# Routed decoder block: the first main expert slot closed after tile 14, the second slot's rows chosen from two loads, and the second expert's weights loaded behind those row loads

**Trace summary.** One profiled execution on the slowest core, in us unless ns is written; L12 is line 12 of the kernel. 1 busy time (PEld: TensorE's weight loads), 2 busy tenths in 40 slices (PEclk: granted clock), 3 DMA queues, 4 the chain that ended last, 5 costly groups with the idle time before them and its releaser, 6 DMA issues.

```text
span 652.8 us, 15278 instructions
## 1 busy us (share of the span) xinstructions
PE 594.6 (91%) x4551; PEld 504.2 (77%) x4552; DVE 452.8 (69%) x948; ACT 375.2 (57%) x858; POOL 285.7 (44%) x274
## 2 busy tenths in 40 slices
PE   3999999999999999999979973999999999999990
PEld 2777787788887787888857542899999999999980
DVE  4666899998999989989999984253535454435330
ACT  4666788877888778877788862241514332424210
POOL 1222133322334333335664563274756574738331
PEclk9999999999999999999989986999999999999995
DMA  8700110111111121111144145565656584744422
GB/s 320 293 2 1 33 66 35 49 50 65 42 58 50 50 92 76 50 50 66 35 134 131 49 117 140 193 151 141 149 148 147 139 217 75 211 87 80 80 49 32
DMA packets 26767, 64.50 MB, mean 99 GB/s; under 512 B 5328, under 2 KB 5328, under 8 KB 24656
## 3 DMA queue, kind: packets, MB, share of 16 engines
q1 hardware_dynamic: 17328, 44.19, 19.5%
q0 software_dynamic: 9392, 19.70, 16.2%
HBM read 45.24 MB, written 18.78 MB: 98 GB/s over the span
## 4 chain that ended last, share of the span: by engine, by line
PE 85%; DVE 4%; issue 3%; DMA 3%; ACT 2%; POOL 1%; SPq 0%; ACTq 0%; POOLq 0%; DVEq 0%
PE qk_ps L548 12%; PE qk_ps L550 11%; PE qk_ps L549 11%; PE t L554 7%; PE att L635 5%; PE vp L548 4%; PE vp L550 4%; PE vp L549 4%; PE att L549 4%; PE att L548 3%; PE att L550 3%; PE att L640 3%; PE att L627 3%; PE qk_ps L554 2%; PE att L646 2%
## 5 line engine op out<-in xcount | busy, mean ns | idle before, releaser
L548 PE MATMUL qk_ps<-wbig,xnT_hi 128*128 (+2 forms) x400 | 146.3, 366 | 11.1 <-issue 4.8
L550 PE MATMUL qk_ps<-wbig,xnT_lo 128*128 (+2 forms) x400 | 139.6, 349 | 0.0
L549 PE MATMUL qk_ps<-wbig,xnT_hi 128*128 (+2 forms) x400 | 139.6, 349 | 0.0
L548 PEld LDWEIGHTS qk_ps<-wbig,xnT_hi 128*128 128x128 f32 x400 | 76.4, 191 | 18.6 <-issue 14.6
L550 PEld LDWEIGHTS qk_ps<-wbig,xnT_lo 128*128 128x128 f32 x400 | 76.2, 190 | 5.8
L549 PEld LDWEIGHTS qk_ps<-wbig,xnT_hi 128*128 128x128 f32 x400 | 76.5, 191 | 4.1
L262 POOL TENSOR_TENSOR yT<-num,rden 128x512 f32<-128x512 f32 x16 | 21.2, 1322 | 125.0 <-issue 111.0
L919 ACT ACTIVATE scratch<-att,nb 128x128 f32<-128x128 f32 x256 | 73.4, 393 | 2.1 <-DVE nb L1310 1.9
L1124 ACT ACTIVATE kA<-qk_ps 128x352 f32<-128x352 f32 x34 | 15.8, 464 | 89.5 <-PE qk_ps L550 89.5
L1633 DVE TENSOR_TENSOR qT<-qk_ps,kA 128x352 f32<-128x352 f32 x34 | 17.8, 525 | 68.2 <-ACT kA L1124 68.2
L924 ACT ACTIVATE scratch<-att 128x512 f32<-128x512 f32 x64 | 38.1, 595 | 31.7 <-PE att L635 31.0
(11 more groups left out here) (201 smaller groups left out, 1499.1 us busy)
## 6 DMA issues: line engine op xcount, KB each, us to landing
wraw<-w_moe SPq DMA_DIRECT2D x16, 1088.0 KB, 5.2
vT<-ctxT SPq DMA_DIRECT2D x16, 256.0 KB, 2.6
ctx_rows<-ctx SPq DMA_DIRECT2D x16, 256.0 KB, 3.1
y_out<-xres SPq DMA_DIRECT2D x16, 256.0 KB, 2.1
x3n_rows<-x3n SPq DMA_DIRECT2D x16, 256.0 KB, 2.0
xres<-x SPq DMA_DIRECT2D x2, 1536.0 KB, 13.9
scratch<-w_qkv SPq DMA_DIRECT2D x4, 512.0 KB, 7.5
scratch<-w_qkv SPq DMA_DIRECT2D x1, 1024.0 KB, 10.6
```

The costliest lines, as they stand in the source:

```text
L548: pe.matmul(dst, hi[:, k, :], w_hi, start=first, stop=False)
L549: pe.matmul(dst, hi[:, k, :], w_lo, start=False, stop=False)
L550: return pe.matmul(dst, lo[:, k, :], w_hi, start=False, stop=last)
```

**Starting point.**

| what | value |
|---|---|
| measured, median of 3 (lowest to highest) | 657.46 us (654.84 to 658.86) |
| profiled execution, its time; its span | 654.49 us; 652.8 us |
| TensorE busy, share of the span | 91% |
| VectorE, ScalarE, GpSimd busy | 69%, 57%, 44% |
| granted clock, 370 to 380, 380 to 390, 390 to 400, 400 to 410, 410 to 420 us | 1.00, 0.82, 0.67, 0.66, 1.00 |
| TensorE busy in the same stretches of 10 us | 8.12, 6.97, 3.01, 6.88, 8.76 us |
| last write of tile 15's entries issued | 389.40 us |
| expert 0's rows read back, issued by SyncE | 391.55 us |
| the two halves of expert 1's weights, issued | 384.22 and 393.04 us |
| last product of slot 0's gate and up starts | 409.25 us |
| slot 1's first product; slot 2's first product | 412.44; 419.21 us |
| one slot in the loop | about 6.68 us (slot transposes at 425.69, 432.37, 439.04 us) |
| first split of expert 2's weights in the loop | 427.03 us, in the pass of slot 2's down projection |

**Computes.**

```python
x = x + attn(layernorm(x), w_qkv, w_proj)              # 16 heads, rope, softmax
x = x + wkv(w, u, layernorm(x), ctx_2048)              # scan over 128 steps
xn = layernorm(x)
scores = einsum('btd,ed->bte', xn, Wg)
topk_s, topk_i = top_k(scores, 2)
probs = softmax(topk_s)
for e in range(8):
    h = silu(xn @ W1[e].T) * (xn @ W2[e].T)
    y += w[..., e:e + 1] * (h @ W3[e].T)               # w: probs scattered to the two experts
x = x + y
```

**Change tried.** The count of expert 0's rows is taken a second time, after tile 14, and the rows are padded to four full slots (`fuller`), so that main slot 0 holds nothing of tile 15. Its ids are read by a load of their own (`main_rows`), behind tile 14's entries, and its gather is issued ahead of tile 15's entries. The rest of expert 0's rows and the first slot of the next expert are read by two loads; VectorE chooses the second slot's ids from the two. Both halves of expert 1's weights are issued behind those loads and the next expert's rows. The split of the second half, and its remainders, move into the prologue of the slot loop, and ScalarE takes slot 0's rows ahead of the first half's split.

```diff
@@ -32,7 +32,7 @@
 
 
 CONSTS = [("ident", P), ("cosq", HD), ("sinq", HD), ("cos", HD), ("sin", HD), ("iota", NS), ("tri", P), ("ones", P), ("thr", 128),
-          ("base", 8), ("full", 8), ("entry", 64)]
+          ("base", 8), ("full", 8), ("fuller", 8), ("entry", 64)]
 
 
 def wait_prev(eng, sem, n):
@@ -101,6 +101,8 @@
         tab = sb("tab", [P, 2, NS], I32)
         tokens = sb("tokens", [P, NS + 16, 2])
         begins = sb("begins", [P, E], I32)
+        other_row = sb("other_row", [P, 1, 2])
+        choice = sb("choice", [P, 2])
         nslot = sb("nslot", [P, 1], I32)
         idg = sb("idg", [P, 3], U32)
         first = sb("first", [P, EARLY, 2])
@@ -197,10 +199,12 @@
                         work(i - stage)
                 body(i, at)
 
-        def slots(eng, body):
+        def slots(eng, body, between=None):
 
             n = eng.value_load(nslot[0:1, 0:1], min_val=E - 3, max_val=NS - 4) + (EARLY + 3)
             body(EARLY + 1, True, False, False)
+            if between:
+                between()
             body(EARLY + 2, True, True, True)
             with eng.Fori(EARLY + 3, n) as k:
                 body(k, True, True, True)
@@ -286,8 +290,8 @@
                 g = pick_of[e]
                 if e == 0:
                     pool.wait_ge(s["table_in"], 16)
-                if e == 11:
-                    pool.wait_ge(s["first_in"], 16)
+                if e == 11 or e == B - 1:
+                    pool.wait_ge(s["first_in"], 16 if e == 11 else 32)
                 pool.wait_ge(s["dest_ok"], g + 1)
                 pool.wait_ge(s["wt_ok"], 2 * g + 2)
                 for k in range(2):
@@ -341,9 +345,9 @@
                 nc.gpsimd.indirect_dma_start(xn[:], None, x3_dram, bass.IndirectOffsetOnAxis(ap=idg[:, 0:1], axis=0)).then_inc(s["m_xg"], 16)
 
             def first_gather():
-                pool.wait_ge(s["x3_out"], 16 * B)
+                pool.wait_ge(s["x3_out"], 16 * (B - 1))
                 pool.wait_ge(s["m_idg"], 1)
-                pool.wait_ge(s["m_xT"], 1)
+                pool.wait_ge(s["m_xT"], 3)
                 gather()
 
             def second_gather():
@@ -406,12 +410,12 @@
             scatter_early(0)
             enter(13)
             enter(14)
+            first_gather()
             enter(15)
             scatter_early(1)
-            first_gather()
-            scatter_early(2)
             second_gather()
             third_gather()
+            scatter_early(2)
             pool.wait_ge(s["x2_out"], 16 * 11)
             pool.wait_ge(s["x2_late"], 16 * (B - 11))
             pool.wait_ge(s["spare_out"], 32)
@@ -474,20 +478,22 @@
                 sp.wait_ge(s["entry_out"], 32 * 11)
                 sp.dma_start(first[:], slot_rows[:, 0:EARLY]).then_inc(s["first_in"], 16)
 
+            def main_rows():
+                sp.wait_ge(s["entry_out"], 32 * (B - 1))
+                sp.wait_ge(s["zero_ok"], 1)
+                sp.dma_start(tokens[:, 0:1, :], slot_rows[:, EARLY:EARLY + 1, :]).then_inc(s["first_in"], 16)
+
             def slot_rows_in(e):
 
                 if e == 0:
                     sp.wait_ge(s["entry_out"], 32 * B)
-                    sp.wait_ge(s["zero_ok"], 1)
-                    a = 0
+                    sp.dma_start(tokens[:, 1:B - EARLY, :], slot_rows[:, EARLY + 1:B, :]).then_inc(s["tokens_in"], 16)
+                    sp.dma_start(other_row[:], slot_rows[:, B:B + 1, :]).then_inc(s["tokens_in"], 16)
                 else:
                     sp.wait_ge(s["begins_ok"], 1)
-                    sp.wait_ge(s["tokens_in"], 16 * e)
+                    sp.wait_ge(s["tokens_in"], 16 * (e + 1))
                     a = sp.value_load(begins[0:1, e:e + 1], min_val=1, max_val=NS - 1)
-                n = B - EARLY if e < 1 else B
-                c = 16 * e + B - n
-                into = tokens[:, 0:n, :] if e == 0 else tokens[:, bass.ds(a, n), :]
-                sp.dma_start(into, slot_rows[:, c:c + n, :]).then_inc(s["tokens_in"], 16)
+                    sp.dma_start(tokens[:, bass.ds(a, B), :], slot_rows[:, 16 * e:16 * e + B, :]).then_inc(s["tokens_in"], 16)
 
             def ctx_in(c):
                 wait_prev(sp, s["qv_ok"], c)
@@ -529,10 +535,12 @@
             x3_to_rows(14)
             x2_to_out(15)
             x3_to_rows(15)
+            main_rows()
+            slot_rows_in(0)
+            slot_rows_in(1)
             load_second(0)
-            slot_rows_in(0)
             load_second(1)
-            for e in range(1, E):
+            for e in range(2, E):
                 slot_rows_in(e)
             for e in range(2, E):
                 for half in range(2):
@@ -687,9 +695,11 @@
                 n = b - a
                 pe.wait_ge(s["picked_ok"], g + 1)
                 pe.wait_ge(s["run_ok"], b)
+                if a == B - 1:
+                    pe.wait_ge(s["raise_ok"], 2)
                 wait_prev(pe, s["sc_ok"], len(gated))
                 wait_prev(pe, s["place_ok"], g)
-                wait_prev(pe, s["short_ok"], len(counted))
+                wait_prev(pe, s["short_ok"], 2 * len(counted))
                 pe.matmul(att[:, 2, E:E + n * E], at["tri"], picked[:, 0:n, :].rearrange("p b e -> p (b e)"), start=True, stop=False)
                 pe.matmul(att[:, 2, E:E + n * E], at["ones"], before[:, g % 2, 0:n, :].rearrange("p b e -> p (b e)"),
                           start=False, stop=True).then_inc(s["rk_ps"], 1)
@@ -749,8 +759,8 @@
                 at(0, proj_v)
             schedule(body, B)
 
-            def count_picks():
-                pe.wait_ge(s["run_ok"], 12)
+            def count_picks(tiles):
+                pe.wait_ge(s["run_ok"], tiles + 1)
                 pe.wait_ge(s["pt_ok"], 4 * B - 1)
                 pe.wait_ge(s["sc_ok"], len(gated))
                 pe.wait_ge(s["place_ok"], len(ranked))
@@ -867,7 +877,7 @@
             turn_y(13)
             gate(12)
             early_x(0)
-            count_picks()
+            count_picks(11)
             turn_kn(14)
             early_gate_up(0)
             early_x(1)
@@ -887,6 +897,7 @@
             gate(14)
             turn_y(15)
             rank(5)
+            count_picks(B - 1)
             early_down(1)
             turn_x3(15)
             gate(15)
@@ -1181,16 +1192,18 @@
             odds(6)
             early_weigh(1)
             early_hhi(2)
+            moe(EARLY, True, False, False)
             split_hi(1, 0)
             split_hi(1, 1)
+            moe(EARLY + 1, False, True, False)
             early_weigh(2)
-            moe(EARLY, True, False, False)
-            split_hi(1, 2)
-            split_hi(1, 3)
-            moe(EARLY + 1, False, True, False)
             act.wait_ge(s["tab_set"], 1)
 
-            slots(act, moe)
+            def last_pieces():
+                split_hi(1, 2)
+                split_hi(1, 3)
+
+            slots(act, moe, last_pieces)
 
         @block.vector
         def _(dve):
@@ -1251,8 +1264,8 @@
             def count(g):
                 a, b = picks[g]
                 dve.wait_ge(s["picked_ok"], g + 1)
-                if a == 11:
-                    dve.wait_ge(s["raise_ok"], 1)
+                if a >= 11 and g % 2 == 0:
+                    dve.wait_ge(s["raise_ok"], 1 if a == 11 else 2)
                 for e in range(a, b):
                     dve.wait_ge(s["run_ok"], e + 1)
                     later = before[:, g % 2, e - a + 1, :] if e + 1 < b else before[:, (g + 1) % 2, 0, :]
@@ -1533,13 +1546,13 @@
                 at(3, gaps)
             schedule(body, B + 1)
 
-            def fill_up():
-
-                dve.wait_ge(s["cnt_ps"], 1)
-                v.tensor_tensor(short[:], at["full"], att[:, 2, 48:48 + E], ALU.subtract).then_inc(s["short_ok"], 1)
-                dve.wait_ge(s["short_ok"], 1)
+            def fill_up(r, goal):
+
+                dve.wait_ge(s["cnt_ps"], r + 1)
+                v.tensor_tensor(short[:], at[goal], att[:, 2, 48:48 + E], ALU.subtract).then_inc(s["short_ok"], 1)
+                dve.wait_ge(s["short_ok"], 2 * r + 1)
                 v.tensor_scalar(short[:], short[:], 0.0, 1.0 / P, ALU.max, ALU.mult).then_inc(s["short_ok"], 1)
-                dve.wait_ge(s["short_ok"], 2)
+                dve.wait_ge(s["short_ok"], 2 * r + 2)
                 v.tensor_tensor(before[:, 0, 0, :], before[:, 0, 0, :], short[:], ALU.add).then_inc(s["raise_ok"], 1)
 
             def early_ids():
@@ -1575,7 +1588,7 @@
                 then(v.tensor_reduce(es, sc, AX_X, ALU.add))
 
             def first_id():
-                dve.wait_ge(s["tokens_in"], 16)
+                dve.wait_ge(s["first_in"], 32)
                 v.tensor_copy(idg[:, 0:1], tokens[:, 0, 0:1]).then_inc(s["m_idg"], 1)
 
             def slot_table():
@@ -1604,11 +1617,14 @@
                 v.memset(hold[:], 0.0).then_inc(s["tab_set"], 1)
 
             def second_id():
+
                 dve.wait_ge(s["tokens_in"], 32)
```

(25 more changed lines are left out.)

**Estimate beforehand.** The prediction took the hand-over from tiles to slots as the bound: 6 us won at slot 0 given back, 1.3 us lost at the third gather, about 1 us to the lower clock, sum +2 us; 659.0 us, range 653.0 to 663.5.

**After the run.** The kernel now needs 1.7% more time.

The changed kernel takes 667.11 us (median; 665.88 to 668.86) against 656.15 us; the ratio is 1.0168 with a 95% interval of 1.0125 to 1.0211. It is slower by 1.7%, outside the range of the prediction. The profiled execution has a span of 664.7 us where the kernel before had 652.8 us.

What follows compares the result with a forecast made beforehand.

Steps and rivals of the forecast that it cites:

- Where the change acts, and no slot more: Hand-over from tiles to slots: TensorE idles 8.35 us for slot 0's rows; padding should add no slot, expert 0 already taking two.
- Slot 0's gain: Slot 0's gather at 391.7, transpose at 395.3, end of its gate and up near 403, 6 us earlier, then given back.
- The wait for the count: Second count waits for tile 14's places at 380.26; the down projection behind it, begun at 378.36 before, starts some 2 us later.
- Slot 1's start: Slot 2's ids read behind the weights: third gather from 406.24 to about 409.5, landing near 413, 1.3 us lost.
- its way to clearly slower: Expert 1's weights and the ids land 3 us later still, slots 1 and 2 run at the low clock: 665 us.
- What follows slot 1: From slot 1 on the kernel is bound by its own matmuls; slot 1 may start at the lower clock, about 1 us more.

**Why the prediction was wrong.**

The main cause of the 1.7%: the change wins slot 0 by making everything that hangs on tile 15's entries later, and on these entries hang the ids of slots 1 and 2, the weights of expert 1 and, behind six more row loads, those of expert 2. The last entry went out at 397.50 instead of 389.40 us. Writing the entries ahead of the first gather again, with all else as changed, took the kernel from 667.1 to 662.0 us, the most of any single edit. The late weights then meet row gathers that were free before: expert 1's meet slot 1's, for which TensorE waits 6.06 us, and expert 2's meet slot 4's. The second meeting, added to the kernel before by itself, cost 4.6 us (0.70%, interval 0.41 to 0.99); no run has the first one alone. The changed kernel's trace runs 1.0 us late already at tile 14's transpose, ahead of the hand-over; differences below are counted from that transpose.

- **Where the change acts, and no slot more: right.** The gain and the loss lie between tile 14's transpose and slot 5's; from there to the end both kernels need 221 us, and as many scatter-adds of main slots run as before, 33.
- **Slot 0's gain: right in kind, mis-sized.** The forecast put the first gather at 391.7 and slot 0's transpose at 395.3 us; they came at 394.93 and 398.43. The wait for the second count was foreseen (1.56 us), but the down projection behind it took 4.33 us instead of 2.82. The granted clock was 0.75 in the 10 us around it (0.82 before), and the transposes ahead of that wait already ran slower (1.12 instead of 0.66 us), so the wait is not what lowered it. The ids of slot 0 had landed at 390.5, but VectorE copied them only at 394.0, behind the placing of tile 15 and the count of slots in its program. Slot 0's transpose came 3.9 us earlier than before, not 6.
- **The wait for the count: a cost, not the main one.** With the count moved behind the down projection the kernel took 663.9 us, 3 us less in medians of four whose intervals overlap. With the entries already ahead of the gather the same edit gave nothing more (661.9 against 662.0 us). In the four traces with the count ahead of the down projection tile 15's transpose came 11.7 to 12.2 us behind tile 14's, in the five with the second count behind it 9.2 to 10.9, and in the two without a second count 8.4 and 10.6: how much of the 3 us is the count and how much the clock stays open.
- **Slot 1's start: the chain was right, its size and one member were not.** The prediction had the chain of entries, row loads, weights and slot 2's ids, and put slot 2's transpose 1.3 us later; it came 5.6 us later. The error grew along the chain: the first gather 3.2 us late by the trace's own time; the second row load 3.85 us instead of under 2; the weights issued at 405.3 instead of 400.4. Left out was slot 1's own gather, issued beside those weights: it took 7.7 us instead of 3.6. That slot 2's ids end last, and not the SiLU behind the weights' split, was shown: with the SiLU 6.7 us earlier slot 2's transpose did not move (44.1 us behind tile 14's, against 43.9), after a wait for slot 2's rows. With the weight loads back in their old places it moved 4.0 us forward, and with the entries first 3.4. The prediction named this path as its way to clearly slower (weights and ids 3 us later still, two slots at the low clock, 665 us) and gave more than 1% slower a chance of 0.10. Two of its sums are off by about half a microsecond, which changes nothing: 405.6 + 2.1 + 1.3 is 409.0 and not 409.4, and 2 us on 657.46 is 659.5 and not 659.0.
- **What follows slot 1: the step that failed outright.** The forecast held the kernel to be bound by its own matmuls from slot 1 on; it gave the lower clock 1 us and let the loop run as before. From slot 2's to slot 5's transpose the changed kernel needs 25.61 us instead of 20.53, 5.1 us more: 1.5 us in the pass behind the long wait, whose first dozen products start 0.29 us apart instead of 0.16 (TensorE at 1.2 instead of 2.4 GHz); 1.6 in the next, of which 1.37 is the wait for slot 4's rows; and 2.0 in the third, again at the lower clock. The prediction followed the weights of expert 1 down SyncE's queue and stopped there. By the traces' own times expert 1's row load goes out 10.4 us later than before (404.86 instead of 394.49); behind it stand six more row loads, 18.1 us together, and then the weights of expert 2, 11.4 us later (425.43 instead of 414.05), which puts a 2.2 MB load on the gather that was free before.
- **The meeting of transfers is the cause of that part.** Added alone to the kernel before it cost 4.6 us. With the count, the entries and the weights all put back in their old order, the kernel was still 0.92% slower and showed this meeting (the gather 8.3 us instead of 3.5). Holding back one half of expert 2's weights there fits: the pass went from 9.32 to 6.72 us and the kernel to 0.58% slower, though these intervals overlap, and the other half also went out later in that trace. The Trainium skill, page "DMA: Bandwidth & Descriptors", section "Queues, rings and completion order", says that each DMA engine takes the queues that have work for it in turn, packet by packet. The trace agrees in part: with the three orders put back, from 427.5 to 430.5 us 97 packets of GpSimd's queue move beside 99 of SyncE's. But GpSimd's queue moved nothing for the first 3.9 us after that gather's issue at 423.11, and in the changed kernel nothing from 428.0 to 432.0, while the weights moved 1.7 MB; in the kernel before, where the weights' packets had not begun, a gather issued at 413.13 had packets moving by 415.0. So some 2 us, about half of the delay, is a late start, and why the first packets come so late is not shown.
- **What stays open.** 0.58% is left with the three orders put back and half of expert 2's weights held back. Part of it is that half, which then comes late (passes of 7.41 and 7.03 us). Another part may be that tile 15's entries were late there too, 21.2 us behind tile 14's transpose instead of 16.0, as they wait for slot 0's row load, which took 4.9 us behind a weight load. No run takes that wait away.

**What to carry to other kernels.**

Before moving a small transfer ahead on a queue, list everything that waits for what it overtakes, to the end of that queue: here a gather that went first pushed back ids, two experts' weights and two later gathers, and the 3.9 us won at slot 0 had become 10.7 us lost by slot 5. An order is worth testing one swap at a time: with the entries written first slot 0's transpose came 1.0 us later and was still 3.0 us ahead of the kernel before, so most of that gain could be kept. A big load that was hidden is hidden only at its old time; ask which latency-bound transfer it will meet at its new one.

**What the runs showed of the hardware.**

- A gather of 256 KB that takes 3.5 us took 7.2, 7.7 and 8.3 us beside 2.2 MB of weights from another queue. Its queue moved its first packets about 4 us after the issue, against less than 2 us where no weights were moving.
- A wait of 1.4 to 3.1 us for such a gather was followed by a pass in which products of the slot loop started 0.29 us apart for some 7 to 12 of them, then 0.16. In the two passes around it such a wait cost 1.6 to 2.6 times its length. In four other kernels with such waits of 0.9 to 1.1 us no slow products followed.
- A row load of 1 KB in small pieces took 3.85 us beside a scatter-add and the load ahead of it, and 4.8 us behind half of an expert's weights on the same queue, against 1.6; 16 KB behind two halves took 6.87 us, against 1.7.
- Entries written by GpSimd were slow to land beside a weight load: the row load that waits for them went out 4.6 us behind the end of the last issue instead of 1.2.
